# Four conditional layers on one core: first layer rewritten around a one-hot matmul and block-diagonal weights, sine work moved

## The chip, the cores and the metric

One core of a Trainium2 chip runs the whole program. The metric is the device time of one execution in microseconds. Engines are named PE (TensorE), DVE (VectorE), ACT (ScalarE), POOL (GpSimd) and SP (SyncE, which here only issues DMAs). All data are float32 or int32.

## What is computed

The input `x` is [32, 32, 128]: 32 batch rows b, 32 positions s, 128 features. Four layers follow one another:

```
L0: h  = gelu(x @ down_W.T + down_b)                  # 128 -> 32
    h  = h @ expert_W[dom[b]].T + expert_b[dom[b]]    # 32 -> 32, one of 16 experts per b;
                                                      # rows whose dom is out of range keep h
    h  = h + domain_emb[clip(dom[b])]
    x  = layernorm(h @ up_W.T + up_b + x) * g0 + be0  # 32 -> 128
L1: x  = layernorm(gelu(x @ Wi[e[b]] + bi) @ Wo[e[b]] + bo + x) * g1[e] + be1[e]   # 128 -> 512 -> 128, 8 experts
L2: one of three small MLPs by cond[b], residual, layernorm
L3: out = rotation of pairs of features by theta[b], phi[b] (sines and cosines)
```

## The kernel before

The program is written engine by engine; each engine's list is executed in order, and semaphores tie the lists together. So what stands ahead of an instruction on its engine delays it even where the data have nothing to do with each other. The 1024 tokens are 8 tiles of 128 tokens (`NT` = 8), four batch rows to a tile.

Layer 0. PE warms up with identity matmuls (`keep_warm`, L398), transposes the 8 tiles of x into `xT` (L405) and the small weights (L410, L411), makes a rank matmul for the window table (L414), and the down projection as 32 x 512 outputs (L419). The expert weights of each batch row are fetched by an indirect DMA on POOL's queue (`wg`, L1004, 32 rows of 4 KB), and so are the biases. DVE masks them (L724, L732) and transposes them in 32 x 32 blocks (L740). PE then makes one 32 x 32 x 32 matmul for each of the 32 batch rows (L428), DVE adds the bias (L767), and per tile PE sums a residual matmul with the centred identity `center` (L440) and the up projection with `upT_c` (L441) in groups of two tiles (`GROUPS_0`). For each group ACT sums squares (L592), POOL makes the reciprocal root (L1043, L1044), DVE scales (L807), PE transposes back (L454) and ACT applies gamma and beta into `x1T` (L608).

The window table. Batch rows are sorted by their layer 1 expert into `NW` = 14 windows of four rows. DVE computes the table in a chain of small dependent steps (L727 to L800, ending in `win_p`), ACT sends it by a DMA into registers' reach (L601), and every engine loads window columns and experts from it. SP cannot start the `wi_st` loads (L353) before that. In this kernel the chain is interleaved on DVE with the steps of layer 0.

Layer 1. For each window w, POOL gathers four columns of `x1T` into `xs` (L1061), PE makes `up(w)` (L467, 8 matmul instructions), ACT the gelu (L633), PE `down(w)` (L480), DVE `norm_stats` (L840, L841), POOL the reciprocal root (L1068, L1069), DVE `normalize` (L848), PE transposes back (`backT`, L492), and DVE or ACT scatters four columns into `x2T` (L854, L620). `down(w)` waits for `normalize(w-2)` and for `residual(w)` (L835), which DVE issues after `normalize(w-2)`. POOL gathers the first four windows ahead of its loop over reciprocal roots.

The sine work. POOL computes the angles in ten small steps (L1022 to L1032) and ACT evaluates them (L583 to L586) between two changes of its function table (L581, L587), all during layer 0. Nothing needs `trig` before the last stage.

## Time and profile before

| | us |
|---|---|
| median of 3 runs | 85.9 (85.74 to 86.78) |
| the profiled execution | 85.31 |
| its span | 83.5 |
| PE busy | 72.3 |
| DVE / ACT / POOL busy | 49.4 / 49.7 / 44.9 |

The span runs from the first to the last instruction of the profiled execution; its own time is 1.8 us longer. Busy times are sums over the span, and no engine's sum says by itself which one sets the end of a stage. Layer 0 lasts until about 24.3 us, layer 1 from there to 59.0 us, layer 2 to 75.4 us, and the rest is normalisation, rotation and storing.

### The profile page before, as it was taken

What the parts mean: (1) busy time and instruction counts of PE and PEld (TensorE: products, weight loads), DVE (VectorE), ACT (ScalarE), POOL (GpSimd) and SP (SyncE); (2) the same over time, 40 slices, a digit from 0 to 9 for tenths busy, and PEclk for the clock granted to TensorE, in tenths of its full rate; (3) what the DMA queues carried; (4) which work ended last, traced back from release to release, by engine and by line L of the source; (5) the groups of instructions that cost most, each with busy time, mean ns of one, the idle gap of its engine ahead of it and who ended that gap; (6) DMA issues with size and microseconds to landing.
All of it is one profiled execution on the core that took longest, in us unless ns stands there. A gap on an engine that the chain in (4) does not pass through costs nothing.

```text
span 83.5 us, 2199 instructions
## 1 busy us (share of the span) xinstructions
PE 72.3 (87%) x529; PEld 61.1 (73%) x529; DVE 49.4 (59%) x192; ACT 49.7 (59%) x162; POOL 44.9 (54%) x144
## 2 busy tenths in 40 slices
PE   2999899999799999599999999796999999999000
PEld 2973499999599999499999999694544466898000
DVE  0676987714545249468585849475880032759990
ACT  1536935367629665657979697654478563738620
POOL 6679976057447466636666573343085701754830
PEclk9999997599999999999999999999999999999996
DMA  0742899500774856625263500000000000000232
GB/s 7 212 106 33 290 272 307 160 0 0 183 252 99 253 178 167 224 75 139 108 177 132 143 16 0 0 8 0 0 0 0 0 0 0 0 0 0 67 120 69
DMA packets 7726, 7.93 MB, mean 95 GB/s; under 512 B 1439, under 2 KB 4866, under 8 KB 7714
## 3 DMA queue, kind: packets, MB, share of 16 engines
q1 hardware_dynamic: 7382, 7.63, 31.4%
q0 software_dynamic: 112, 0.14, 0.7%
q14 instruction: 8, 0.07, 0.3%
q8 instruction: 4, 0.07, 0.3%
q10 hardware_dynamic: 220, 0.03, 0.2%
HBM read 7.27 MB, written 0.52 MB: 93 GB/s over the span
## 4 chain that ended last, share of the span: by engine, by line
PE 58%; DMA 11%; DVE 11%; issue 5%; SPq 5%; POOL 3%; ACT 2%; DVEq 1%
PE bank L467 11%; PE bank L480 10%; PE bank L518 9%; DMA wg<-in_L_cond_expert_W,dom_idx 5%; DMA wi_st<-in_L_cond_Wi 5%; PE bank L428 5%; PE bank L398 4%; PE bank L440 2%; PE bank L441 2%; PE bank L535 2%; PE bank L523 2%; PE bank L524 2%; DMA dom_i<-in_itok_B 2%; POOL rstd L1044 2%; PE bank L538 2%
## 5 line engine op out<-in xcount | busy, mean ns | idle before, releaser
L633 ACT ACTIVATE hT<-bank,vecT 128x128 f32<-128x128 f32 x56 | 16.1, 375 | 5.7 <-PE bank L467 5.5
L467 PE MATMUL bank<-xs,wi_st 128*128 128x128 f32 x112 | 15.1, 278 | 0.9 <-DMA wi_st<-in_L_cond_Wi 0.9
L480 PE MATMUL bank<-wo,hT 128*128 x112 | 14.9, 276 | 0.0
L467 PEld LDWEIGHTS bank<-xs,wi_st 128*128 128x128 f32 x112 | 13.6, 192 | 1.5 <-DMA wi_st<-in_L_cond_Wi 1.3
L480 PEld LDWEIGHTS bank<-wo,hT 128*128 128x128 f32 x112 | 13.6, 192 | 0.0
L398 PE MATMUL bank<-ident 128*128 128x128 f32 x66 | 10.9, 314 | 1.6 <-POOL ident L987 1.6
L620 ACT ACTIVATE x2T<-bank,vecT 128x32 f32 x28 | 8.4, 376 | 5.5 <-PE bank L492 4.0
L398 PEld LDWEIGHTS bank<-ident 128*128 128x128 f32 x66 | 9.5, 220 | 2.6 <-POOL ident L987 1.6
L1061 POOL COPY xs<-x1T 128x32 f32 x54 | 9.1, 213 | 3.0 <-ACT x1T L608 2.0
L848 DVE TENSOR_SCALAR z<-bank,mv,rstd 128x128 f32<-128x128 f32 x14 | 5.7, 410 | 8.3 <-POOL rstd L1069 6.1
L649 ACT ACTIVATE h<-bank,vecT 128x512 f32<-128x512 f32 x10 | 6.9, 687 | 4.6 <-PE bank L518 2.4
L1068 POOL TENSOR_SCALAR vpe<-mv 128x1 f32<-128x1 f32 x14 | 3.1, 224 | 11.4 <-DVE mv L841 11.4
L1069 POOL TENSOR_TENSOR rstd<-vpe,mhalf 128x1 f32<-128x1 f32 x14 | 8.0, 569 | 1.2
L592 ACT ACTIVATE squares<-bank 128x128 f32<-128x128 f32 x16 | 4.3, 275 | 5.4 <-PE bank L538 2.7
L854 DVE TENSOR_SCALAR x2T<-bank,vecT 128x32 f32 x28 | 6.9, 304 | 0.9 <-issue 0.4
L518 PE MATMUL bank<-x2T,w 128*128 128x512 f32 x16 | 7.3, 597 | 0.1
L1043 POOL TENSOR_SCALAR vpe<-sumsq 128x2 f32<-128x2 f32 (+1 forms) x9 | 1.7, 191 | 10.4 <-ACT squares L592 10.2
L1079 POOL TENSOR_TENSOR h<-h,holds 128x512 f32<-128x512 f32 x4 | 4.4, 1126 | 4.8 <-ACT h L649 4.8
L1044 POOL TENSOR_TENSOR rstd<-vpe,mhalf 128x2 f32<-128x2 f32 (+1 forms) x9 | 6.1, 679 | 0.7
L518 PEld LDWEIGHTS bank<-x2T,w 128*128 128x128 f32 x16 | 3.0, 190 | 3.6 <-issue 3.3
L840 DVE BATCH_NORM_STATS2 st<-bank 128x6 f32<-128x128 f32 x14 | 4.1, 294 | 2.0 <-PE bank L480 1.6
L492 PE MATMUL bank<-ident,z 128*128 128x128 f32 (+1 forms) x16 | 3.9, 276 | 1.4 <-DVE z L848 1.4
(151 smaller groups left out, 137.7 us busy)
## 6 DMA issues: line engine op xcount, KB each, us to landing
wi_st<-in_L_cond_Wi SPq DMA_DIRECT2D x14, 256.0 KB, 2.8
x_tok<-in_x SPq DMA_DIRECT2D x2, 256.0 KB, 3.2
out_x<-y SPq DMA_DIRECT2D x4, 128.0 KB, 1.8
w<-in_L_cond_w_sr SPq DMA_DIRECT2D x1, 128.0 KB, 2.3
w2s<-in_L_cond_w_sr SPq DMA_DIRECT2D x1, 128.0 KB, 2.7
w<-in_L_cond_w_nr SPq DMA_DIRECT2D x1, 64.0 KB, 2.6
w<-in_L_cond_w_tsr SPq DMA_DIRECT2D x1, 64.0 KB, 2.3
w_last<-in_L_cond_w_nr SPq DMA_DIRECT2D x1, 64.0 KB, 2.8
```

The source lines that it names most:

```text
L398: T.matmul(bank[b][:, 0:P], ident[:, :], ident[:, :], start=True, stop=True)
L467: last = T.matmul(up_chunk(w, c), wi_st[:, w % 3, c * P:(c + 1) * P], xs[:, w % NXS, :], start=True, stop=True)
L480: last = T.matmul(o, hT[:, w % 2, c * P:(c + 1) * P], wo[:, bass.ds(e, 1), c, :], start=False, stop=(c == NC1 - 1))
L518: T.matmul(bank[L2_BANK[h, k]][:, :], w1[:, k, :], x2T[:, h * HC:(h + 1) * HC], start=True, stop=True).then_inc(l2_psum, 1)
L620: last = V.activation(x2T[:, bass.ds(c, S)], z1T(v, 1, [j]), ACT.Identity, bias=vecT[:, bass.ds(e + R_BE1, 1)], scale=vecT[:, bass.ds(e + ...
L633: last = V.activation(hT[:, w % 2, c * P:(c + 1) * P], up_chunk(w, c), ACT.Gelu, bias=vecT[:, bass.ds(e * NC1 + (R_BI + c), 1)])
L649: V.activation(dst, bank[L2_BANK[h, k]][:, :], ACT.Gelu, bias=vecT[:, r:r + 1]).then_inc(l2_gelu, 1)
L848: V.tensor_scalar(z1[:, w % LAG, :], bank[6 + w % 2][:, 0:D], mv1[:, w % 2, 0:1], rstd1[:, w % 2, 0:1], ALU.subtract, ALU.mult).then_inc(z ...
L854: last = V.tensor_scalar(x2T[:, bass.ds(c, S)], z1T(w, 0, [j]), vecT[:, bass.ds(e + R_G1, 1)], vecT[:, bass.ds(e + R_BE1, 1)], ALU.mult, A ...
L1044: V.tensor_tensor(rstd[:, ts], vpe[:, ts], mhalf[:, 0:len(group)], ALU.pow).then_inc(rstd_ready, 1)
L1061: last = V.tensor_copy(xs[:, w % NXS, j * S:(j + 1) * S], x1T[:, bass.ds(c, S)])
L1069: V.tensor_tensor(rstd1[:, w % 2, :], vpe1[:, w % 2, :], mhalf[:, 0:1], ALU.pow).then_inc(rstd1_ready, 1)
```

## The change

- The indirect DMAs are gone. All 16 experts' weights are loaded as they lie (`ew`, 16 rows of 4 KB, on ACT's queue, plus two rows for out-of-range indices that DVE fills), and a one-hot matrix `pick` times `ew` gives each batch row's weights in PSUM; a third matmul picks bias plus embedding (`eb`). These three matmuls stand ahead of the transposes of x on PE.
- ACT's queue issues ten DMAs ahead of ACT's first instruction (before: two). On SP the index loads are gone, the bias of the down projection is loaded four times, once for each group of 32 partitions, and the two `wo` loads (1 MB each) are issued after all vector rows, not between them.
- DVE transposes the picked weights straight from PSUM, and DVE and ACT copy them into block-diagonal [128 x 128] weights `w_diag`. The down projection writes four groups of 32 partitions; the expert matmuls are 8 of [128 x 128] x 32 columns, the up projections 2 of [128 x 128] x 512 columns with `up_diag`. Residual matmuls come first, on `xbT`, which is `xT` plus the up bias, added by POOL.
- Groups of layer 0 are two of four tiles (before: four of two). The fillers `GELU_WAIT` and `BIAS_WAIT` of PE are gone, `L0_WAITS` is (2, 6).
- DVE works off the window table without interruption, and both bias additions stand behind it. POOL's list gets fills of `w_diag`, `up_diag` and of the tail of `x1T` (before: on DVE).
- POOL's ten sine steps stand behind the first four gathers and ahead of the loop over reciprocal roots; ACT's evaluation with its two table changes stands behind the last gelu of layer 1, ahead of the last scatters.

The core of the diff:

```diff
 PE
+            pe.wait_ge(pick_ready, 1)
+            pe.wait_ge(ld_ew, 16)
+            pe.wait_ge(ew_rows_ready, 1)
+            picked = pick.rearrange("e g s -> e (g s)")
+            for h in range(2):
+                T.matmul(bank[4 + h][:, :], picked[:, :], ew[:, h * HC:(h + 1) * HC], start=True, stop=True)
+            pe.wait_ge(eb_ready, 1)
+            T.matmul(bank[3][:, 0:A], picked[:, :], eb[:, :], start=True, stop=True).then_inc(wg_psum, 1)
 (transposes of x, small weights, rank matmul as before)
+            for g in range(NG):
+                pe.wait_ge(xT_ready, g // 2 + 1)
+                last = T.matmul(bank[2][g * A:(g + 1) * A, 0:NK * S], downT[:, :],
+                                xT[:, g * NK * S:(g + 1) * NK * S], start=True, stop=True)
+            (center matmuls on xbT for all 8 tiles, after xb_ready)
-            keep_warm(GELU_WAIT, 5)
-                for k in range(HB):
-                    b = h * HB + k
-                    last = T.matmul(bank[4 + h][0:A, k * S:(k + 1) * S], wgT[:, :, b], hid[:, b * S:(b + 1) * S],
+            for k in range(NK):
+                last = T.matmul(bank[3 - k // 4][:, k % 4 * S:(k % 4 + 1) * S], w_diag[:, k, :], hid[:, k * S:(k + 1) * S],
+            pe.wait_ge(up_diag_ready, NG)
             for h in range(2):
                 pe.wait_ge(hid2_ready, h + 1)
+                T.matmul(bank[L0_BANK[h]][:, :], hid2[:, h * P:(h + 1) * P], up_diag.rearrange("p g d -> p (g d)"),
 ACT
+            act.dma_start(dom_i[:, :], everywhere(idx_domain, NE)).then_inc(ld_dom, 16)
+            act.dma_start(ew[2:NE, :], expert_W.rearrange("e o a -> e (o a)")).then_inc(ld_ew, 16)
+            act.dma_start(exp_i[:, :], everywhere(idx_expert, B)).then_inc(ld_exp, 16)
+            act.dma_start(expcol_i[:, :], col(idx_expert)).then_inc(ld_exp, 16)
             act.dma_start(down_rows[:, :], down_W).then_inc(ld_du, 16)
+            act.dma_start(up_rows[:, :, :], up_W[:, None, :].to_broadcast([D, NG, A])
+            act.dma_start(eb[2:NE, :], expert_b).then_inc(ld_eb, 16)
+            act.dma_start(emb[2:NE, :], domain_emb).then_inc(ld_eb, 16)
+            act.dma_start(emb[0:1, :], domain_emb[0:1, :]).then_inc(ld_eb, 16)
+            act.dma_start(emb[1:2, :], domain_emb[E0 - 1:E0, :]).then_inc(ld_eb, 16)
...
+            for g in range(NG):
+                V.activation(up_diag[g * A:(g + 1) * A, g, :], upT[g * A:(g + 1) * A, :], ACT.Identity,
+                             bias=up_mean[g * A:(g + 1) * A, 0:1]).then_inc(up_diag_ready, 1)
+            act.wait_ge(win_ready, 1)
+            act.dma_start(win.rearrange("a (w n) -> a w n", n=WROW), win_p[0:NW, :]).then_inc(ld_win, 16)
 (behind the loop over windows)
+            V.activation(warm[:, 1:2], warm[:, 3:4], ACT.Sin)
+            act.wait_ge(angles_ready, 1)
+            (three activations of Sin into trig)
+            V.activation(warm[:, 2:3], warm[:, 3:4], ACT.Gelu)
             rest = [(v, *old_registers(v)) for v in range(NW - LAG, NW) if slots(v, 1)]
 DVE
+            dve.wait_ge(ld_eb, 64)
+            V.tensor_tensor(eb[:, :], eb[:, :], emb[:, :], ALU.add).then_inc(eb_ready, 1)
+            dve.wait_ge(wg_psum, 1)
+            for h in range(2):
+                V.transpose(wgT[:, h * S // 2:(h + 1) * S // 2, :].rearrange("a o b -> a (o b)"), bank[4 + h][:, :]
+            V.transpose(bsumT[:, :], bank[3][:, 0:A]).then_inc(bsum_ready, 1)
+            for g in range(2):
+                last = V.tensor_copy(w_diag[g * A:(g + 1) * A, :, g * A:(g + 1) * A],
+                                     wgT[g * A:(g + 1) * A, :, 0:NK].rearrange("a o k -> a k o"))
             dve.wait_ge(rank_psum, 1)
             (the whole window table, then)
+            dve.wait_ge(bsum_ready, 1)
+            for h in range(2):
+                add_bias(h)
 POOL
+            V.memset(w_diag[:, :, :], 0.0).then_inc(zeros_ready, 1)
+            V.memset(up_diag[:, :, :], 0.0).then_inc(up_zeros_ready, 1)
+                V.tensor_scalar(xbT[:, h * HC:(h + 1) * HC], xT[:, h * HC:(h + 1) * HC], up_col[:, 0:1], 1.0,
+                                ALU.add, ALU.mult).then_inc(xb_ready, 1)
+            V.memset(x1T[:, PAD:], 0.0).then_inc(pad_ready, 1)
...
             for w in range(NXS):
                 gather(w)
+            pool.wait_ge(ld_bat, 32)
+            (the ten sine steps)
             for w in range(NW):
                 pool.wait_ge(mv1_ready, w + 1)
```

## Rows read from the trace of the kernel before

**Rows 1.** Busy time by stage: us, busy (instructions) per engine, granted clock, DMA share, GB/s.
```profile
14.25:16.90 2.65, 2.65 (x12) 2.65 (x13) 1.89 (x8) 1.38 (x4) 0.00 (x0) 0.50 0.63 170
...
59.00:75.40 16.40, 16.39 (x74) 10.18 (x75) 7.16 (x17) 9.10 (x22) 7.44 (x10) 1.00 0.00 0
75.40:83.50 8.10, 1.76 (x16) 1.57 (x15) 5.83 (x29) 3.77 (x18) 3.48 (x8) 0.90 0.22 66
```

**Rows 2.** Timeline of the start, queue of ACT and PE: start us, us, engine, line, operation.
```profile
1.24 0.44 ACTq L558 DMA_DIRECT2D up_rows<-in_L_cond_up_W  x1
...
4.45 1.11 PE L405 MATMUL bank<-ident,x_tok 128*128 128x128 f32 x4
```

**Rows 3.** DMA issues by line: queue, count, KB each, us from issue to landing.
```profile
dom_i<-in_itok_B SPq DMA_DIRECT2D x1, 0.1 KB, 1.6
...
bat<-in_condB_theta SPq DMA_DIRECT2D x1, 16.0 KB, 4.2
```

**Rows 4.** Timeline of DVE and POOL while POOL fills a tile.
```profile
8.10 0.95 POOL L1015 MEMSET hid<- 128x1024 f32 x1
...
8.21 0.88 DVE L732 TENSOR_SCALAR wg<-wg,dom 32x32 f32<-32x32 f32 x1
...
9.13 1.23 DVE L740 STREAM_TRANSPOSE wgT<-wg 32x1024 f32<-32x1024 f32 x1
```

**Rows 5.** Timeline, first and last step of the window table on DVE.
```profile
7.88 0.21 DVE L727 TENSOR_SCALAR first<-bank,win_place 32x9 f32<-32x9 f32 x1
...
16.12 0.15 DVE L800 TENSOR_TENSOR win_p<-slot,pad_col 32x4 int32<-32x4 f32 x1
```

**Rows 6.** Timeline from the last tiles of layer 0 to the first expert matmul.
```profile
20.06 0.29 ACT L592 ACTIVATE squares<-bank 128x128 f32<-128x128 f32 x1
...
22.01 0.61 DVE L807 TENSOR_SCALAR z<-bank,rstd 128x128 f32<-128x128 f32 x2 [0.33 <-POOL rstd L1044]
...
23.16 0.57 ACT L608 ACTIVATE x1T<-bank,vecT 128x256 f32<-128x256 f32 x1 [0.31 <-PE bank L454]
...
24.36 2.21 PE L467 MATMUL bank<-xs,wi_st 128*128 128x128 f32 x16
```

**Rows 7.** Costliest groups of the page, two of POOL: count, busy us, mean ns, idle before.
```profile
L1079 POOL TENSOR_TENSOR h<-h,holds 128x512 f32<-128x512 f32 x4 | 4.4, 1126 | 4.8 <-ACT h L649 4.8
L1044 POOL TENSOR_TENSOR rstd<-vpe,mhalf 128x2 f32<-128x2 f32 (+1 forms) x9 | 6.1, 679 | 0.7
```

**Rows 8.** Timeline of the sine block, first and last on POOL, table load on ACT.
```profile
10.13 0.29 POOL L1022 TENSOR_TENSOR ang_q<-bat,quad 128x64 f32<-128x64 f32 x1
...
13.22 0.25 POOL L1032 TENSOR_TENSOR ang<-ang,whole 128x32 f32<-128x32 f32 x1
...
13.96 1.28 ACT L587 ACT_TABLE_LOAD   x1
...
15.26 0.20 ACT L587 ACTIVATE warm<-warm 1x1 f32<-1x1 f32 x1
```

**Rows 9.** Timeline of the expert stage, POOL and DVE, with idle time before and its releaser.
```profile
25.66 1.46 POOL L1061 COPY xs<-x1T 128x32 f32 x8 [0.37 <-issue]
...
28.21 0.25 POOL L1068 TENSOR_SCALAR vpe<-mv 128x1 f32<-128x1 f32 x1 [1.10 <-DVE mv L841]
...
29.23 0.41 DVE L848 TENSOR_SCALAR z<-bank,mv,rstd 128x128 f32<-128x128 f32 x1 [1.11 <-POOL rstd L1069]
...
31.34 0.41 DVE L848 TENSOR_SCALAR z<-bank,mv,rstd 128x128 f32<-128x128 f32 x1 [1.08 <-POOL rstd L1069]
...
36.74 0.30 DVE L840 BATCH_NORM_STATS2 st<-bank 128x6 f32<-128x128 f32 x1 [0.60 <-PE bank L480]
```

**Rows 10.** Timeline of ACT at the end of the expert stage.
```profile
52.39 1.16 ACT L633 ACTIVATE hT<-bank,vecT 128x128 f32<-128x128 f32 x4
...
55.09 1.19 ACT L620 ACTIVATE x2T<-bank,vecT 128x32 f32 x4 [1.54 <-issue]
```

**Rows 11.** Chain of waits, the first layer of the third stage: start us, us, what.
```profile
59.01 5.39 PE bank L518 x12
```

More of the change, by code:

```diff
@@ L431, in _ @@
-            keep_warm(BIAS_WAIT, 1)
-            pe.wait_ge(up_ready, 1)
-            pe.wait_ge(center_ready, 1)
+            for g in range(NG):
+                pe.wait_ge(xT_ready, g // 2 + 1)
+                last = T.matmul(bank[2][g * A:(g + 1) * A, 0:NK * S], downT[:, :],
+                                xT[:, g * NK * S:(g + 1) * NK * S], start=True, stop=True)
+            last.then_inc(hid_psum, 1)
+            pe.wait_ge(center_ready, 1)
+            pe.wait_ge(wgT_ready, 2)
+            for h in range(2):
+                pe.wait_ge(xb_ready, h + 1)
+                for t in range(h * HALF, (h + 1) * HALF):
+                    T.matmul(tile0(t), xbT[:, t * P:(t + 1) * P], center[:, :], start=(t < 2), stop=False,
+                             skip_group_check=True)
@@ L597, in _ @@
                 sum_squares(group, tile0)
-                if g == 1:
-                    act.wait_ge(win_ready, 1)
-                    act.dma_start(win.rearrange("a (w n) -> a w n", n=WROW), win_p[0:NW, :]).then_inc(ld_win, 16)
             act.wait_ge(small_psum, 2)
             V.copy(vecT[:, :], bank[6][:, 2 * P:2 * P + NR]).then_inc(small_ready, 1)
-            act.wait_ge(small_ready, 3)
-            for g, group in enumerate(GROUPS_0):
+            act.wait_ge(small_ready, 2)
+            for g in range(len(GROUPS_0)):
                 act.wait_ge(z0T_psum, g + 1)
-                V.activation(x1T[:, group[0] * P:(group[-1] + 1) * P], bank[Z0T_BANK[g]][:, 0:len(group) * P],
+                V.activation(x1T[:, 0:PAD].rearrange("p (j h c) -> p j h c", h=2, c=P)[:, :, g, :], tiles(Z0T_BANK[g]),
                              ACT.Identity, bias=vecT[:, R_BE0:R_BE0 + 1],
@@ L747, in _ @@
-            after(n)
-            n = step(V.tensor_tensor(c_tri[:, :, :], tri[:, :, :], nw_e[:, None, :].to_broadcast([B, E1, E1]),
-                                     ALU.mult))
-            after(bias)
-            bias = step(V.transpose(bsumT[:, :], bsum[:, :]))
-            dve.wait_ge(up_sum_ready, 1)
-            mean = step(V.tensor_scalar(up_mean[:, :], up_sum[:, :], -1.0 / D, None, ALU.mult))
-            after(n)
+            then(V.tensor_reduce(nw_e[:, :], c_nw[:, :, :], AX.X, ALU.add))
@@ L800, in _ @@
             V.tensor_tensor(win_p[:, 0:BT], slot[:, :], pad_col[:, :], ALU.add).then_inc(win_ready, 1)
+            dve.wait_ge(bsum_ready, 1)
+            for h in range(2):
+                add_bias(h)
             for g, group in enumerate(GROUPS_0):
@@ L1028, in _ @@
-            then(V.tensor_scalar(turns[:, :, :], ang[:, :, :], 1 / (4 * HALF_PI), ROUND, ALU.mult, ALU.add))
-            then(V.tensor_scalar(turns[:, :, :], turns[:, :, :], ROUND, None, ALU.subtract))
-            for n, part in enumerate((TWO_PI_HIGH, TWO_PI_LOW)):
-                then(V.tensor_scalar(whole[:, :, :], turns[:, :, :], -part, None, ALU.mult))
-                last = V.tensor_tensor(ang[:, :, :], ang[:, :, :], whole[:, :, :], ALU.add)
-                if n == 0:
-                    then(last)
```

256 lines of the change are left out of this document (124 added, 132 removed).

## Prediction, made before the changed kernel was run

> **What bounds the kernel now.** I read the chain of waits first, then the busy times by stage, then the timeline of each stage. No engine is the bound throughout. In layer 0 (0 to 24.3 us) it is a chain over all engines, in which PE's own speed counts for little. From 59.0 to 75.4 us PE is busy 16.39 of 16.40 us at full clock [rows 1], so whatever moves the start of that stage moves the end of the kernel by as much. Layer 1, between them, looks like PE's stage too, but the timeline of DVE says more. `normalize` of window 1 starts 2.11 us after that of window 0, and DVE sat idle 1.1 us before each, waiting for POOL's reciprocal root; POOL in turn had waited 1.10 us for DVE's statistics [rows 9]. That is a loop of latencies (residual, statistics, root, normalise) with a period of 2.1 us and no reserve. Over the 14 windows DVE is held up by PE alone once for long, 0.60 us before the statistics at 36.74 [rows 9], where PE had waited for a late `wi_st` load. `down(w)` waits for `normalize(w-2)` and `residual(w)`, so what delays this loop delays PE soon after.
>
> **The start.** ACT's queue now issues ten DMAs. One takes 0.44 us [rows 2], so the tenth starts at about 0.8 + 9 x 0.44 = 4.8. From issue to landing the trace has between 1.6 and 4.2 us [rows 3]; the last is a single small row, but it lands in traffic, so I take 2.4 and the bounds 6.4 and 9.0. `eb` lands at 7.2, DVE adds, PE picks the bias: 7.5. The transposes of x stand behind that on PE and start at 7.6 where they started at 4.45 [rows 2]. The picks of `ew` themselves, two of 512 columns, lie before that and cost nothing: 12 instructions of two matmuls each took 5.39 us for six such matmuls [rows 11], 0.90 each, 4.0 to 5.8 here; were `ew` later than 5.4, it would push the rest. Eight transposes of x and the two small ones take 2.2 us at the rate of the row (four in 1.1); the rank matmul follows at 9.8. ACT's table load moves behind its issues too and is over by 6.5, before the first copy of `xT`.
>
> **DVE's chain.** The two transposes of the picked weights are half the size of the old one (1.23 us for 1024 columns [rows 4]): 7.5 to 8.8, the biases to 9.0, two copies into `w_diag` to 9.9. Then the window table, 25 instructions. In the old kernel it ran from 7.88 to 16.27 [rows 5], but 4.0 us of that were steps of layer 0 and waits for PE; summed from one step to the next without these it is 4.4 us. Undisturbed it would end at 14.3.
>
> It will not be undisturbed. While POOL filled `hid2` (8.10 to 9.05), a DVE `tensor_scalar` of 32 elements a partition took 0.88 us and ended at 9.09, with POOL's fill [rows 4]; the transpose that ran beside the next fill did not suffer. So DVE's `tensor_scalar` and copies wait for a running POOL instruction. New on POOL are two additions of 128 x 512 (`xbT`), from 9.4 to about 11.4, and the fill of 1792 columns of `x1T`, moved there from DVE. The old trace has no such addition. Its bounds are half the fill of 1024 columns, 0.5 us [rows 4], and the two-input multiply of 512 columns, 1.13 us [rows 7]; I take 0.8. The fill costs 0.95 x 1792 / 1024 = 1.7 us, about 12.0 to 13.6. I count 0.7 us lost at the second `w_diag` copy, 0.5 at the next steps, and 1.0 where `c_w` meets the fill: 2.1 in all, bounds 0 and 3.5. The table is done at 16.4.
>
> Both bias additions stand behind the table. PE has long made its eight expert matmuls (hid at 11.3 after ACT's gelu, residual matmuls to 13.1, expert matmuls to 15.0, all hidden under DVE's chain; without DVE's losses PE would be the later one, at about 15.0). The addition ends at 16.75, and the wide matmuls at 17.65 and 18.55 (0.90 each).
>
> **The groups of four.** Squares are 0.29 us a tile [rows 6], so 1.0 to 1.1 us a group: 18.7 and 19.8. The root of two columns takes 0.68 us [rows 7]; four cost between that and 1.36, I take 0.9, with `vpe` 1.2: 19.9 and 21.1. Scaling is 0.61 for two tiles [rows 6], 1.2 for four: 22.3. Four transposes 1.1: 23.4. `x1T` of 512 columns 0.65 for the 0.57 of 256 [rows 6]. From the start of that step to the first expert matmul it took 1.2 [rows 6], now 1.25: layer 1 starts at 24.65 instead of 24.36. **Term 1: +0.3 us**, bounds -1.6 (no lock, early landings) and +2.5.
>
> What the change saves in layer 0 is real: the gather (landing at 7.2), 64 short expert matmuls, and half speed of PE's clock from 14.25 to 16.90, where the granted clock was 0.50, that is 1.2 of 2.4 GHz [rows 1]. The late start, the table in front of the additions and the coarser groups take it back.
>
> **SP's queue.** With `wo` behind all vector rows, `wi_st` could wait behind `wo`; its three first loads start once the window table has landed, near 19, and `up(0)` is not before 24. Hidden, with 2 us of cover. Five more small issues at 0.44 lie earlier and cost nothing.
>
> **POOL's sine steps.** They run from 10.13 to 13.47 in the old kernel, 3.34 us, under other work [rows 8]. Now they stand between the gathers, which ended at 27.12, and the root of window 0, which began at 28.21 [rows 9]. So that root comes 27.12 + 3.34 - 28.21 = 2.25 us later. Behind it wait `normalize(0)`, `residual(2)`, `down(2)` and the whole loop, which has a period of 2.1 and cannot catch up. PE's stall at the `wi_st` load gives back DVE's 0.60 us idle at 36.74. **Term 2: +1.65 us**; bounds +0.35 (if PE and not the loop sets the pace, the two PE waits for `wi_st`, 1.3 us, and 0.35 of slack swallow the rest) and +2.25.
>
> **ACT's sine block.** Its last gelu ends at 52.39 + 1.16 = 53.55 [rows 10]. The block is two table loads of 1.28, two dummies of 0.20 [rows 8] and three sines of about 0.2: 3.5 us, to 57.05. ACT's scatter of window 11 (1.19 [rows 10], then from 55.09) ends at 58.3, two of half the size follow, and x2T is complete at 59.7 instead of 58.9; PE's next stage, at 59.01 before, follows it. The register loads of 1.54 us that ACT showed as idle [rows 10] now hide under the block. **Term 3: +0.75 us**, bounds 0 and +1.5. The first ACTIVATE behind the load at 13.96 + 1.28 starts at 15.26 [rows 8], 0.02 us after it.
>
> The Trainium skill's page "ScalarE: Activation LUTs", section "What ACT_TABLE_LOAD costs", gives each switch a drain of about 1.38 us on top of 1.28, so 2.66. By that rule, an estimate from the page, the block would be 2.7 us longer and the result near 91. The row with 0.02 us between load and next activation speaks against it, and I give it 1 in 50 (inside the late case below).
>
> **Sum.** 85.3 + 0.3 + 1.65 + 0.75 = 88.0 against the profiled execution. That one is the fastest of those shown (the median is 85.9, 0.6 above it), so against the median I put 88.4.
>
> **Rivals.**
> - *No lock, layer 0 gains* (not slower): small `tensor_scalar` steps do not wait for POOL. For it: of the steps in the old chain only one shows the wait alone, the others merely ended with it. The table is then done at 14.3 and PE's expert matmuls, at 15.0, decide; term 1 becomes -1.1, the time 87.0, within 2%. The deciding point is win_ready before 15. Chance 0.22.
> - *PE sets the pace of layer 1*: then term 2 is 0.35 and the time 87.1. Against it: the period of 2.11 with both engines waiting for each other [rows 9]. Chance 0.10.
> - *Both, with landings at 6.4*: 85.3 - 1.6 + 0.35 + 0.3, about 84.4, or less if ACT's block finds more cover: faster at the edge. Chance 0.06.
> - *Late*: PE's clock drops in the thinned layer 0, or `eb` lands at 9. In the old trace the clock was at half when PE had done short expert matmuls for 3 us, yet after the last matmuls it averaged 0.90 over 8.10 us with only 1.76 us of work [rows 1]. Idle stretches here are 1.8 and 2.6 us. Half clock would double 1.8 us of wide matmuls or the last transposes and first window: +1.5, 89.9. Chance 0.12.
>
> Forecast 0.50: the three terms as above. The range goes from 86.1 to 90.2: below lie the last case of gains and part of the two before it. A measurement of this kernel tells about 2% from no change. Slower by over 2% (above 87.6): most of the forecast and the late case, 0.58; within: 0.35; faster: 0.07.
>
> **What would show it.** The first transpose of x near 7.6; `win_p` on DVE near 16.4 with a `tensor_scalar` ending together with POOL's fill; `up(0)` near 24.6; POOL's root of window 0 directly behind the sine steps, and DVE's normalise still every 2.1 us; ACT's scatter of window 11 directly behind a table load, ending after DVE's scatters. I am wrong if layer 1 starts before 23, if the interval from `up(0)` to the third stage stays at 34.6 us, or if PE's clock is at half where I have it full.

## The result: slower by 6.3%, where 2.9% was forecast

| | before | after |
|---|---|---|
| median, us | 86.34 (85.74 to 87.73, 4 runs) | 91.24 (90.97 to 93.15, 4 runs) |
| ratio | | 1.063 (95% interval 1.057 to 1.069) |
| profiled execution, us | 85.31 (span 83.5) | 90.97 (span 89.2) |
| PE / DVE / ACT / POOL busy, us | 72.3 / 49.4 / 49.7 / 44.9 | 71.4 / 49.5 / 50.1 / 43.2 |

Executions more than 1.5% above the fastest of their kernel are left out of ratios and intervals; where too few remain, no ratio is given. The time lies above the forecast's range (86.1 to 90.2). The engines' sums have hardly moved, so the 5.7 us are waits and order. The timeline divides them at four milestones, all in us from the start of the profiled execution:

| | before | after | change | forecast |
|---|---|---|---|---|
| first transpose of x | 4.45 | 9.62 | +5.17 | +3.15 |
| `x1T` complete (term 1) | 23.73 | 26.94 | +3.21 | +0.3 |
| first `normalize` | 29.23 | 34.61 | +5.38, so +2.17 more | +2.25 more |
| last `normalize` | 57.28 | 61.88 | +4.60, so 0.78 less | 0.60 less |
| third stage starts | 59.01 | 64.65 | +5.64, so +1.04 more (term 3) | +0.75 more |

From there to the end both take the same: 24.5 us. Terms 2 and 3 came nearly as forecast, with +1.39 (2.17 less 0.78) and +1.04; term 1 was ten times its size. (`normalize` scales a window of layer 1 on DVE; `x1T` is the output of layer 0.)

**The start.** The chain of waits of the kernel after (start, duration, what) shows who holds the transposes of x (L421).

```profile
0.78 0.63 ACTq L573
...
5.15 3.66 DMA emb<-in_L_cond_domain_emb
8.83 0.19 DVE eb L759
9.06 0.63 PE bank L416 x2
9.70 1.05 PE bank L421 x4
```

The chain begins on ACT's queue, ten DMAs long. The tenth is a single row of `emb`, issued at 5.15 (4.8 forecast) and landed 3.66 us later (2.4 forecast, from the 1.6 to 4.2 of [rows 3]). After it the bias pick takes 0.63 at half clock.

PE had nothing to do meanwhile. The windows of PE in the same kernel: stretch, its length, PE busy (instructions), granted clock, DMA share, GB/s.

```profile
6.00:8.00 2.00, 1.01 (x3) 1.00 0.07 11
8.00:10.00 2.00, 0.94 (x4) 0.59 0.15 28
10.00:12.00 2.00, 2.00 (x10) 0.50 0.17 33
12.00:14.00 2.00, 2.00 (x13) 0.50 1.01 285
14.00:16.00 2.00, 2.00 (x13) 0.70 1.05 289
...
24.00:26.00 2.00, 1.82 (x13) 0.86 0.82 248
26.00:28.00 2.00, 2.00 (x11) 0.50 0.05 14
```

The granted clock is the fourth figure. In PE's idle time from 7.0 to 9.06 it falls to 0.50, 1.2 of 2.4 GHz, and stays there until about 15; after the idle 20.8 to 23.9 again from 25.5.

**The lock.** DVE, POOL and one group of PE of the kernel after, 12.9 to 18.5 us:

```profile
12.96 0.73 POOL L1033 TENSOR_SCALAR xbT<-xT,up_col 128x512 f32<-128x512 f32 x1 [0.54 <-ACT xT L590]
13.13 0.57 DVE L781 TENSOR_SCALAR n_left<-n_e,win_place 32x8 f32<-32x8 f32 x1
...
14.18 1.59 POOL L1043 MEMSET x1T<- 128x1792 f32 x1
14.34 1.45 DVE L786 TENSOR_SCALAR c_w<-cw,iota_p 32x8 f32<-32x8 f32 x1
...
16.40 1.87 PE L452 MATMUL bank<-hid,w_diag 128*128 128x32 f32 x16
...
18.30 0.15 DVE L814 TENSOR_TENSOR win_p<-slot,pad_col 32x4 int32<-32x4 f32 x1
```

The last line is the table's last step. `c_w` has 8 elements a partition and takes 1.45 us; it ends at 15.79, where POOL's fill ends at 15.77, as the step of [rows 4] did. `n_left` ends at 13.70 with the addition to `xbT`, at 13.69. The expert matmuls (L452) end at 18.27, the table at 18.45.

**The groups of four**, from the first root to layer 1:

```profile
21.59 1.04 POOL L1050 TENSOR_TENSOR rstd<-vpe,mhalf 128x4 f32<-128x4 f32 x1
...
22.73 1.13 DVE L824 TENSOR_SCALAR z<-bank,rstd 128x128 f32<-128x128 f32 x4 [3.87 <-POOL rstd L1050]
...
24.02 1.12 DVE L824 TENSOR_SCALAR z<-bank,rstd 128x128 f32<-128x128 f32 x4 [0.15 <-POOL rstd L1050]
...
26.16 0.78 ACT L632 ACTIVATE x1T<-bank,vecT 128x512 f32<-128x512 f32 x1 [0.71 <-PE bank L470]
```

Against [rows 6] each step is longer and starts only when four tiles are there.

**POOL's sine steps and the loop behind them**, POOL and DVE:

```profile
30.21 0.29 POOL L1074 TENSOR_TENSOR ang_q<-bat,quad 128x64 f32<-128x64 f32 x1
...
33.28 0.25 POOL L1084 TENSOR_TENSOR ang<-ang,whole 128x32 f32<-128x32 f32 x1
33.61 0.23 POOL L1091 TENSOR_SCALAR vpe<-mv 128x1 f32<-128x1 f32 x1
```

```profile
34.61 0.41 DVE L865 TENSOR_SCALAR z<-bank,mv,rstd 128x128 f32<-128x128 f32 x1 [2.44 <-POOL rstd L1092]
...
36.72 0.41 DVE L865 TENSOR_SCALAR z<-bank,mv,rstd 128x128 f32<-128x128 f32 x1 [1.08 <-POOL rstd L1092]
```

The root of window 0 follows the angle steps without a gap, and the period is 2.11 us as before [rows 9].

**ACT's sine block:**

```profile
57.04 1.15 ACT L657 ACTIVATE hT<-bank,vecT 128x128 f32<-128x128 f32 x4
58.21 1.28 ACT L664 ACT_TABLE_LOAD   x1
59.51 0.20 ACT L664 ACTIVATE warm<-warm 1x1 f32<-1x1 f32 x1
...
62.06 2.49 ACT L644 ACTIVATE x2T<-bank,vecT 128x32 f32 x8 [0.51 <-PE bank L508]
```

The scatter of window 11 starts 3.87 us after the last gelu's end at 58.19 and runs into those of the last two windows.

### The profile page after: what moved, and what is told of

It reads as the page before. It is cut to its first block, busy times and chain, and to the rows that moved or that the text cites. A ratio compares the mean times of both kernels' runs of the same rounds, so it can differ in the third digit from the quotient of the medians.

```text
span 89.2 us, 2074 instructions
## 1 busy us (share of the span) xinstructions
PE 71.4 (80%) x461; PEld 58.5 (66%) x461; DVE 49.5 (55%) x191; ACT 50.1 (56%) x164; POOL 43.2 (48%) x143
## 4 chain that ended last, share of the span: by engine, by line
PE 46%; DVE 13%; POOL 8%; issue 8%; ACT 7%; ACTq 6%; DMA 4%; POOLq 2%; DVEq 1%
PE bank L496 9%; PE bank L483 8%; PE bank L534 8%; DMA emb<-in_L_cond_domain_emb 4%; POOL rstd L1050 2%; PE bank L421 2%; ACT squares L620 2%; PE bank L551 2%; PE bank L493 2%; PE bank L539 2%; PE bank L540 2%; POOL xs L1067 2%; POOLq L287 2%; PE bank L554 2%; PE bank L552 2%
## 5 line engine op out<-in xcount | busy, mean ns | idle before, releaser
L405 PE MATMUL bank<-ident 128*128 128x128 f32 x48 | 9.0, 354 | 1.6 <-POOL ident L1005 1.6
L405 PEld LDWEIGHTS bank<-ident 128*128 128x128 f32 x48 | 8.2, 262 | 1.7 <-POOL ident L1005 1.6
L1049 POOL TENSOR_SCALAR vpe<-sumsq 128x2 f32<-128x2 f32 (+2 forms) x7 | 1.3, 193 | 11.9 <-ACT squares L620 11.9
L1050 POOL TENSOR_TENSOR rstd<-vpe,mhalf 128x2 f32<-128x2 f32 (+2 forms) x7 | 5.4, 768 | 0.6
```

Source lines behind the costliest of these rows:

```text
L405: T.matmul(bank[b][:, 0:P], ident[:, :], ident[:, :], start=True, stop=True)
L1050: V.tensor_tensor(rstd[:, ts], vpe[:, ts], mhalf[:, 0:len(group)], ALU.pow).then_inc(rstd_ready, 1)
```

## The experiments

Eighteen kernels, each an edit of the kernel before or of the changed one; the later ones join several edits. Times are compared with runs of the kernel before on the same chip. `x1T` means the moment at which `x1T` is complete in the profiled execution.

### Terms 2 and 3: the sine work

**old_sines_moved.** The kernel before, with both pieces of sine work moved to the places that the change gives them.

```diff
 POOL, behind the first four gathers
+            (ten angle steps), last.then_inc(angles_ready, 1)
 ACT, behind the loop over windows
+            (Sin dummy, three sines, Gelu dummy)
```

> The kernel before with the two sine blocks alone moved (POOL's ten steps behind the first four gathers, ACT's block behind the last gelu); layer 0 untouched. Theory, from the two traces: the blocks cost 1.4 us on POOL (root of window 0 late by 2.2, 0.7 given back where DVE waited for PE) plus 1.0 on ACT, so 2.4 us over the kernel before: ratio 1.028, window 0 normalised at about 31.4 instead of 29.2, third stage at about 61.4. Rival, the blocks are hidden and all 5.6 us of the change lie in layer 0: ratio 1.00 to 1.005. Second rival, they cost what is missing from my prediction, 4 us or more: ratio 1.05.

Median 89.98, ratio 1.048 (1.042 to 1.055). From `x1T` to the first `normalize` 7.68 us (before 5.50), from there to the last 27.35 (28.05), from there to the third stage 2.73 (1.73): the three changes +2.18, -0.70 and +1.00 are those of the whole change (+2.17, -0.78, +1.04). The theory had 2.4 us and a ratio of 1.028; the other 2.16 us lie ahead of `x1T`, where nothing was added and two pieces of work were taken out. PE's down projection (L419), the same four matmuls of 512 columns at the same place, took 3.62 us here and 1.90 in the kernel before:

```profile
7.00 0.34 PE L414 MATMUL bank<-before,ones 32*32 32x41 f32 x2
7.27 3.62 PE L419 MATMUL bank<-xT,downT 128*32 128x512 f32 x4
```

That is PE at half speed until about 10.8 instead of about 7, the first sign that PE's speed at the start differs between kernels. Whether it makes the whole 2.16 us, and why it came late here, no run shows.

**old_act_block_moved.** ACT's block alone.

```diff
 ACT, behind the loop over windows
+            (Sin dummy, three sines, Gelu dummy)
```

> The kernel before with only ACT's sine block behind the last gelu; POOL's steps stay early. Theory: window 0 is normalised at 29.2 as before, ACT's scatter of window 11 ends 2.3 us later than before and the third stage starts 1.0 us later: ratio 1.012. Rival, PE and DVE cover ACT there: ratio 1.00. Rival, the table switches cost a drain each: 3.7 us later, ratio 1.04.

88.66 median, the fastest 87.17, beside a median of 85.86 of the kernel before. In the profile, taken on the execution of 87.17, all before the last `normalize` is within 0.9 us, and from there to the third stage it is 2.73 us as in the run above: term 3 is ACT's block by itself. The other three executions (88.57 to 89.88) lie far above the 1.0 us that theory and profile have; what they lost is not on record.

```profile
53.24 1.15 ACT L625 ACTIVATE hT<-bank,vecT 128x128 f32<-128x128 f32 x4
54.41 1.28 ACT L631 ACT_TABLE_LOAD   x1
...
58.27 1.72 ACT L612 ACTIVATE x2T<-bank,vecT 128x32 f32 x6 [0.51 <-PE bank L492]
```

**pool_sines_early** and **both_sines_early.** The changed kernel, with the angle steps ahead of the additions to `xbT`, then with ACT's two table changes back in layer 0 as well.

```diff
 POOL
+            (quad selects, ten angle steps)
             def add_up_bias(h):
 ACT (second run alone)
+            (Sin dummy, three sines) behind the squares and the copy of vecT, ahead of the gammas
+            (Gelu dummy) behind the gammas
```

> The changed kernel with POOL's ten sine steps ahead of the two additions on xT, where POOL idles for 6 us; ACT's block stays behind the last gelu. Theory: the root of window 0 comes 1.2 us earlier against up(0), which itself is late by PE's fillers, and 1.0 to 1.4 us reach the end: 90.0, ratio 1.045. Rival, PE's late start of up(0) (its fillers at half clock) takes the place of POOL's steps: 0.5 us or less.

> As pool_sines_early, and ACT's block taken from behind the last gelu: its Sin half between the last squares and the gammas of layer 0, its return to the gelu table behind the last of these, where ACT waited 2.3 and 2.5 us. Theory: another 1.0 us off, 89.0, ratio 1.033, and the scatter of window 11 ends within 1.5 us of the last gelu. Rival, ACT's block now delays x1T by as much: no gain over pool_sines_early.

pool_sines_early: 90.82 median, ratio 1.044 (1.034 to 1.054), against 1.063 for the whole change. From `x1T` to the first `normalize` it takes 6.27 instead of 7.67, so most of the steps' cost leaves the path, but 0.74 of that is lost again, because the stall at the late `wi_st` load no longer swallows it. `x1T` stays at 27.04 (26.94). both_sines_early: 89.29 median, its fastest execution 87.88; last `normalize` to third stage 1.74 us, as in the kernel before, and from `x1T` to the last `normalize` 33.97 (34.94 in the changed kernel, 33.55 before). So term 3 goes whole when the work goes back, and of term 2's 1.39 us 0.42 are left.

**old_residual_ahead.** Does DVE's order hold the loop of 2.1 us? The kernel before, with `residual(w+1)` issued ahead of the wait for the root.

```diff
-                residual(w, e_next)
+            residual(0, e_next); residual(1, window_expert(ENG.DVE, 1))
+                (in the loop) residual(w + 1, e_next) ahead of normalize(w - 1)
```

> The kernel before with one thing moved: DVE makes the residual of window w+1 while it waits for POOL's root of window w-1, and not behind that window's normalise. Theory, layer 1 is paced by the loop of latencies over DVE and POOL (2.1 us a window against PE's 2.01): the loop loses the residual's 0.2 to 0.3 us, falls to 1.85 to 1.9, PE sets the pace throughout, and the third stage starts 0.5 to 0.9 us earlier: 85.2, ratio 0.990 to 0.994. Rival, PE sets the pace anyway and the loop only follows it: 1.00, with normalise still every 2.1 us after 47 us.

Ratio 1.003 (0.998 to 1.009) in 12 runs: nothing. DVE's idle time ahead of the first `normalize`s shrank from 1.1 to about 0.5 us, but most steps from one to the next fell only from 2.09 or 2.11 to between 2.04 and 2.10, and the expected gain of half a microsecond was wrong. One reason stands in the chain of waits of the kernel before:

```profile
30.64 3.86 DMA wi_st<-in_L_cond_Wi
34.50 0.04 issue
34.54 1.16 PE bank L467 x8
```

It reaches the later windows through SP's issues and this load, not through the loop; behind the load PE takes 2.01 us a window (36.81 to 38.82), hardly less than the loop. In old_residual_ahead the load landed at 35.55, 1.05 later with `x1T` 0.59 later, and the step of `normalize` across the stall was 3.54 instead of 2.79. So what the loop gains ahead of the load is lost again in waiting for it.

### Term 1: the parts of layer 0

**fill_early.** POOL's fill of the tail of `x1T` ahead of everything.

```diff
             V.memset(up_diag[:, :, :], 0.0).then_inc(up_zeros_ready, 1)
+            V.memset(x1T[:, PAD:], 0.0).then_inc(pad_ready, 1)
```

> The changed kernel with POOL's fill of the tail of x1T moved ahead of its first wait (to about 5.2 to 6.8 us), nothing else. Theory, the shared lock: the step c_w, 1.45 us beside that fill, takes 0.2, the table ends at 17.2 instead of 18.45, and 1.2 us of it reach the end if PE's eight expert matmuls are done (they end at 18.3, so half or less: 0.3 to 0.6 us): 90.5, ratio 1.057. Rival, c_w waits for something else: it still takes over 1 us and the time stays 91.2.

```profile
5.16 1.58 POOL L1029 MEMSET x1T<- 128x1792 f32 x1
```

```profile
14.46 0.22 DVE L786 TENSOR_SCALAR c_w<-cw,iota_p 32x8 f32<-32x8 f32 x1
```

90.9 median, ratio 1.051 (1.043 to 1.059), an interval that just touches the changed kernel's. `c_w` takes 0.22 instead of 1.45, the table's last step comes at 17.25 instead of 18.30 and `x1T` at 25.87 instead of 26.94. This meeting costs the 1.0 us that it was given, and all of it reaches `x1T`; the profiled execution is 0.87 shorter, where 0.3 to 0.6 was expected. PE's expert matmuls end at 18.09, and only the second bias addition waits for them (0.50 us). The rows fit what the Trainium skill's page "SBUF — State Buffer" states in the section "Who interferes with whom": a `tensor_scalar` on DVE can take the port pair that it shares with GpSimd, and whoever holds the pair blocks the other for the whole instruction. The two rows of 1.45 and 0.22 us agree.

**old_groups_of_four.** The kernel before with two groups of four tiles.

```diff
-GROUPS_0 = ((0, 1), (2, 3), (4, 5), (6, 7))
+GROUPS_0 = ((0, 1, 2, 3), (4, 5, 6, 7))
```

> The kernel before with layer 0 normalised in two groups of four tiles instead of four of two, nothing else of the change. Theory, each of squares, root and scaling is a longer step before the next engine may start: x1T complete 0.8 to 1.3 us later, ratio 1.01 to 1.015. Rival, the fewer fixed costs pay for it (two roots of four columns instead of four of two): within 0.3 us.

The fillers between the groups go with them (`L0_WAITS` (2, 6) for (2, 2, 2, 6)), as in the change. Ratio 1.017 (1.006 to 1.029); `x1T` 25.12 instead of 23.73. The coarser groups cost 1.4 us here. In the changed kernel groups of two weren't tried, so their price there is open.

**x_before_picks.** Transposes of x and rank matmul ahead of the picks.

```diff
-            (picks)
             (transposes of x, small weights, rank matmul)
+            (picks)
```

> The changed kernel with the transposes of x, the small weights and the rank matmul ahead of the three pick matmuls on PE. Theory, the change loses 2 us because everything on PE stands behind the bias rows that land at 8.8: x transposed from 4.5 on, the rank matmul off DVE's path, DVE's window table from 11.0 to 11.5 instead of 12.55, PE active where its clock fell at 8.4; x1T complete 1.2 to 2.0 us earlier, total 89.3 to 90.0, ratio to the kernel before 1.04 to 1.05. Rival, DVE's own chain from the bias rows sets the table's end anyway: within 0.5 us of the changed kernel (1.06).

93.93 median, its fastest execution 92.39: slower still, and neither theory had that. x starts at 4.32, but PE then waits until 6.92 for `up_rows`, and the picks of the weights run at half speed, 3.78 us for four matmuls from 8.69. The block weights come later than in the changed kernel, and `x1T` is complete at 28.41.

**bias_rows_first.** The bias and embedding rows ahead on ACT's queue.

```diff
+            (eb and emb: four dma_start, their addition on DVE too) ahead of exp_i, expcol_i, down_rows, up_rows
```

> The changed kernel with the four loads of expert bias and embedding rows issued third to sixth on ACT's queue, and DVE's addition of them ahead of the index work. Theory, the place in the queue makes them late: they land at 5.5 to 6.5 instead of 8.8, x is transposed 2 us earlier, the total falls by 1.0 to 2.0 us: 89.3 to 90.2, ratio 1.035 to 1.045. Rival, the landing is set by the traffic and not by the place (3.7 us from issue to landing whatever the place) and the index rows and small weights become late instead: 0.5 us or less.

Ratio 1.059 (1.048 to 1.070), not to be told from the changed kernel's. DVE adds the rows at 5.99 instead of 8.83, 2.8 us earlier, but the transposes of x start at 8.96, only 0.66 earlier, and `x1T` is complete at 26.36, 0.58 earlier. PE's picks took 3.75 us where the changed kernel shows 1.95:

```profile
5.02 3.75 PE L414 MATMUL bank<-ew,pick 18*128 18x512 f32 x4 [0.48 <-issue]
8.56 0.47 PE L416 MATMUL bank<-eb,pick 18*128 18x32 f32 x2
8.96 1.11 PE L421 MATMUL bank<-ident,x_tok 128*128 128x128 f32 x4
```

**fillers_on_pe.** Identity matmuls into PE's gaps.

```diff
+            keep_warm(8, 2)
             pe.wait_ge(eb_ready, 1)
+            keep_warm(12, 2)
             (wait for z0, second transposes)
```

> The changed kernel with identity matmuls as fillers in PE's two idle stretches: 8 behind the picks of the weights, while the bias rows land, and 12 behind the transposed vector rows, while roots and scaling run. Nothing waits for them but PE's own list. Theory, half clock costs 1.4 us ahead of x1T: granted clock 1.0 from 8 to 16 and from 25 on, rank matmul 0.7 to 1.0 us earlier, last transposes 0.4 us shorter, total 1.0 to 1.4 us less than the changed kernel: about 90.0, ratio 1.045. Rival, the clock lies beside the path (DVE and the landings set the pace): granted clock full but within 0.4 us, ratio 1.06.

92.72 median, the fastest two executions 91.66 and 91.98: no gain.

```profile
9.45 0.66 PE L422 MATMUL bank<-ident,x_tok 128*128 128x128 f32 x4
...
17.80 3.02 PE L461 MATMUL bank<-up_diag,hid 128*128 128x512 f32 x4 [1.83 <-DVE hid L794]
```

Four transposes took 0.66 us instead of 1.12 and the rank matmul came 1.3 us earlier. PE was then done early with its share, idled from 16 to 17.8 behind DVE's table, and its clock fell just for the wide matmuls, 3.02 us instead of 1.95. Of the 1.0 us that the table came earlier (last step at 17.28) 0.58 reached `x1T`, at 26.36. The loss of the profiled execution, 0.7 us against the changed kernel's, lies far behind: from the last `normalize` to the end it took 28.5 us instead of 27.3, with a granted clock of 0.74 from 61.4 to 64.6 and 0.95 in the third stage, where the changed kernel has 1.00.

### Putting repairs together

**four_repairs** joins fill_early, bias_rows_first, both_sines_early and old_residual_ahead in the changed kernel; **four_repairs_fillers** adds fillers on PE and puts each bias addition inside the table.

```diff
 (the four edits above)
 DVE, second run alone
+            add_bias(0), add_bias(1) between the last steps of the table
```

> The changed kernel with four repairs together: POOL's fill moved early, the bias rows first in ACT's queue, both sine blocks out of layer 1, and the residual a window ahead. Theory, the parts add: against the changed kernel 1.0 (fill) + 0.7 (rows) + 1.4 and 1.0 (sines) + 0.5 (residual) = 4.6 us, so about 86.6, ratio 1.005. Rival, the repairs overlap, since PE's half clock takes the place of what is removed: ratio 1.02 or more.

> As four_repairs, with fillers on PE (4 behind the picks of the weights, 12 behind the transposed vector rows) and both bias additions of layer 0 inside the window table. Theory, where half clock on PE is what still holds layer 0 back: granted clock 1.0 up to the first expert matmul and another 0.8 to 1.2 us off: 85.6, ratio 0.99 to 1.0. Rival, the clock falls elsewhere instead, as it did with the fillers alone: no gain over four_repairs.

Ratios 1.047 (1.034 to 1.059) and 1.045 (1.035 to 1.055), far from 1.005. The theory that the repairs add is false. The angle steps wait for `bat`, which lands at 9.35, end at 13.03 and push the additions to `xbT` to 13.13; the center matmuls behind these start at 13.97 and run at half speed (0.22 us each), the table's last step is at 16.75, but the wide matmuls start at 19.08, behind PE's expert matmuls:

```profile
13.13 1.36 POOL L1056 TENSOR_SCALAR xbT<-xT,up_col 128x512 f32<-128x512 f32 x2
...
13.97 3.56 PE L445 MATMUL bank<-center,xbT 128*128 128x128 f32 x16 [0.74 <-POOL xbT L1056]
```

`x1T` is complete at 27.83, and from there to the third stage it takes 34.94 us, less than the 35.28 of the kernel before: all that is left of the loss lies in layer 0. In the second run the bias additions inside the table make it wait for PE instead: its last step is at 20.12, `x1T` at 27.97.

### Is it the landing or PE's clock?

**bias_pick_behind** takes the wait for the late rows away: the bias pick stands behind the rank matmul, and DVE adds the rows and transposes the biases behind the transposes of the weights. **bias_pick_behind_fill_early** adds the early fill, **late_pick_fill_sines** the early sine work to both, with ACT's block where both_sines_early has it and not where the expectation puts it.

```diff
             for h in range(2):
                 last = T.matmul(bank[4 + h][:, :], picked[:, :], ew[:, h * HC:(h + 1) * HC], start=True, stop=True)
+            last.then_inc(wg_psum, 1)
-            pe.wait_ge(eb_ready, 1)
-            T.matmul(bank[3][:, 0:A], picked[:, :], eb[:, :], start=True, stop=True).then_inc(wg_psum, 1)
             (transposes of x, rank matmul)
+            pe.wait_ge(eb_ready, 1)
+            T.matmul(bank[3][:, 0:A], picked[:, :], eb[:, :], start=True, stop=True).then_inc(wg_psum, 1)
```

> The changed kernel, with only the bias pick (the one matmul that waits for the late bias and embedding rows) moved behind the transposes of x and the rank matmul; the two picks of the weights stay ahead. DVE adds the rows and transposes the biases behind the transposes of the weights. Theory L (the late landing of those rows, not the one-hot picks or the clock, is what term 1 missed): the transposes of x start right behind the weights' picks, near 7.1 instead of 9.6, the table's last step moves from 18.3 to about 16.1, x1T is complete near 24.7 instead of 26.9, and the kernel gains 2.2 us, ratio 1.037. Rival C (PE's clock): x starts near 7.1 as well, but the steps of PE up to the rank matmul run at half clock and the table's last step gains under 1.2 us; ratio 1.050 to 1.060. Rival D (DVE or POOL decides, by their copies, additions and fills): the table starts by 2 us earlier but meets POOL's additions in other places; gain 1 to 1.5.

> As the run before, and POOL's fill of the tail of x1T moved ahead of the additions to xbT (near 5 us). Theory L with the lock: the gain of 2.2 us and the 1.0 us of the earlier fill add, x1T complete near 23.7, which is the old kernel's 23.7, so that only terms 2 and 3 are left: about 88.3 us, ratio 1.028. Rival: the two hide each other, since with an early table PE's expert matmuls decide when hid2 is there: 2.4 us in all, ratio 1.035.

> As the run before, and POOL's angle steps and ACT's sine block back in layer 0 (POOL: ahead of the additions to xbT; ACT: the first table load behind the copies of hid, the second behind the send of the table). If the terms add, x1T is complete near 24.2 and the third stage starts near 60.0 instead of 64.65: 86.6 us, ratio 1.005. Rival: as in the run with four repairs, the angle steps push the additions and with them PE's residual matmuls into a half clock stretch; x1T then is complete near 26.5 and the ratio is 1.035 or more.

92.76, 92.37 and 90.56 us; ratios of the last two 1.069 (1.054 to 1.083) and 1.045 (1.035 to 1.055). Theory L, that the landing is what was missed, fails for the time: it had a ratio of 1.037, about 89.0 us, and the four executions took 90.62 and 92.74 to 92.91. The profiled one is that of 92.91; in it and in the next run's (92.70) `x1T` comes at 27.20 and 27.12, later than in the changed kernel. What the shortest one looked like is not on record. PE of bias_pick_behind:

```profile
5.06 3.75 PE L414 MATMUL bank<-ew,pick 18*128 18x512 f32 x4 [0.52 <-issue]
8.74 1.11 PE L420 MATMUL bank<-ident,x_tok 128*128 128x128 f32 x4
...
13.12 3.78 PE L447 MATMUL bank<-center,xbT 128*128 128x128 f32 x16
16.70 2.07 PE L454 MATMUL bank<-hid,w_diag 128*128 128x32 f32 x16
18.60 1.96 PE L462 MATMUL bank<-up_diag,hid 128*128 128x512 f32 x4
```

There is no gap between 8.74 and 20.5. The picks take 3.75 us, so x starts only 0.9 earlier; the center matmuls take 3.78 (2.66 in the kernel after), and the bias additions behind the table, whose last step is at 17.40, wait for the expert matmuls of PE, which end at 18.77. PE has become the bound of layer 0 in this execution. With the early fill the table's last step is at 16.52, and `x1T` stays where it was: the rival of that run had the reason right and its gain of 2.4 us wrong. late_pick_fill_sines, profiled in its longest execution (92.97; the others 89.45 to 91.35), has the wide matmuls at 3.76 us and `x1T` at 30.51. One line of each profile, the four pick matmuls (duration in ns, least, median and most), first the kernel after, then bias_pick_behind:

```profile
L414 PE MATMUL bank<-ew,pick x4: 587/588/663, 5.1 to 6.4; 18*128 18x512 f32 x4
```

```profile
L414 PE MATMUL bank<-ew,pick x4: 1052/1052/1185, 5.1 to 7.8; 18*128 18x512 f32 x4
```

**longer_warm_up**, **pick_behind_longer_warm_up** and **pick_behind_fill_warm_throughout** ask whether more work at the start brings the clock up: 8 identity matmuls instead of 6, alone, with the bias pick behind, and with the early fill and fillers behind the wide matmuls as well.

```diff
-WARM_UP = 6
+WARM_UP = 8
```

> The changed kernel with 8 identity matmuls at the start instead of 6 (2.93 us of PE work before the picks become about 3.9, without a gap ahead of the picks). In the profiles so far the four matmuls of the weights' picks took 587 ns each in four kernels and 1052 in others, with the same code up to there. Theory W (work without a gap at the start makes the clock rise before the picks): the picks take 587 ns each; as the wait for eb hides them here either way, x still starts near 9.6 and the time stays within 0.5 us of the changed kernel: ratio 1.055 to 1.065. Rival (the rise does not depend on it): some of the picks at 1052 ns, no change of time either.

> The bias pick behind the transposes of x, as in bias_pick_behind, and 8 identity matmuls at the start. In bias_pick_behind PE ran at half clock from the picks (1052 ns each) to the center matmuls (3.78 us for 16) and the gain was lost there. Theory W: the picks take 587 ns each and end near 7.5, x starts near 7.5, the rank matmul near 9.2, the table's last step comes near 16, x1T is complete near 24.8, ratio 1.035. Rival (the late rise stays, as PE's work is the same otherwise): x near 9.3, nothing gained, ratio 1.06 to 1.08.

> As the run before, with POOL's fill of the tail of x1T moved early, and 12 identity matmuls on PE behind the wide matmuls, where it idles 3 us before the second transposes. Theory W: table's last step near 15, PE's expert matmuls near 15.5, x1T complete near 23.8, and first expert matmul directly after it: 88.3 us, ratio 1.028. Rival: PE at half clock somewhere between 5 and 19 takes 2 us or more of it back: ratio over 1.045.

91.87, 93.19 and 90.93 us; ratios 1.082 (1.066 to 1.099), 1.097 (1.083 to 1.110) and 1.066 (1.045 to 1.088). `x1T` at 27.23, 27.49 and 26.41. Theory W is false: with the longer start the picks took 588 ns in the first and 1056 in the other two. The second kernel repeats the loss of bias_pick_behind, with x at 9.03. In the third the second transposes and the first window are at full clock, which brings `up(0)` from 28.48 to 27.04, and yet the center matmuls (3.50 us) and the expert matmuls behind them hold `hid2` until 18.6. No version of the changed kernel came near the kernel before: the lowest medians are 89.29 to 89.52.

## Why the prediction was wrong

Direction, place of the three terms and two of their sizes held; the size of term 1 did not.

**Term 1, +0.3 forecast, +3.21 measured: the failed step.** It was a sum over a chain, and the chain was the right one: the last emb row, eb, bias pick, transposes of x, rank, table, bias additions, wide matmuls, groups of four. Taken link by link it missed at two of three:
- *"I take 2.4"* for the landing of the last row. It took 3.66, behind an issue 0.35 later, and from there to the transposes of x it was 0.81 instead of 0.4, with the bias pick at half clock (0.63). Together they start 2.0 us later than forecast (9.62, not 7.6). The row for a far larger transfer in traffic, 4.2 [rows 3], was the near one, and the price was drawn toward the small transfer's 1.6 instead. The prediction calls 4.2 the most in that trace, but one row of the same view has more:

```profile
bat<-in_condB_phi SPq DMA_DIRECT2D x1, 16.0 KB, 4.7
```

- From the start of x to the end of the table 8.83 us, forecast 8.8. The sum held, in part by luck. The lock is real, and `n_left` and `c_w` lost 0.35 and 1.2 by it; but the 0.7 counted for the second `w_diag` copy did not come, since that copy had begun at 11.46, before POOL's addition at 11.54 (in fillers_on_pe, where the addition began first, at 10.91, the copy took 0.79 instead of 0.38). In its place stood 0.69 us of waiting for the rank matmul on PE, whose transposes ran at the half speed that [rows 2] already had. The prediction had no such wait.
- From the end of the table to `x1T` 8.49 us, forecast 7.65. No single step missed by much: from the first wide matmul to the squares 1.14 (0.90), the first group's squares 1.35 (1.05), `vpe` and root 1.31 and 1.30 (1.2 each), `x1T` 0.78 (0.65), against which the last transposes gave back 0.1. Small optimistic prices gave 0.85 us.

So 2.0 + 0.0 + 0.85 = 2.9 is the miss. That is where the time went in this trace. It is not what each cause would give back: with the late landing taken away `x1T` came 0.6 earlier in bias_rows_first and no earlier in bias_pick_behind, while in both profiles the picks ran at half speed and PE took the place of the landing. Already in this trace its expert matmuls end at 18.27 and the table at 18.45, though fill_early still gained 1.07 there; with PE at half speed up to the center matmuls it is the later. The prediction named *"PE's clock drops in the thinned layer 0, or `eb` lands at 9"* as one late case of 1.5 us; both came at once, and the last of its own signs of being wrong, the clock at half where it had it full, with them. The runs show two parts of the 3.21 with a price of their own, the fill at 1.0 us, which the forecast had, and, on the old kernel, the groups of four at 1.4. How landing and clock share the miss stays open, as no profiled execution had an early landing with a full clock.

**Term 2, +1.65 forecast, +1.39 measured.** The delay of the first root, 2.25 by the sum, is 2.17; the stall given back is 0.78 instead of 0.60. old_sines_moved has the same two numbers, 2.18 and 0.70. The rival that PE sets the pace is out for this term: it had +0.35, and the first `normalize`s come every 2.11 us, where PE behind the stall of the kernel before made a window in 2.01. The two lie close, though, and the loop as the prediction wrote it has a wrong member: with `residual` taken out of it in old_residual_ahead the steps stayed at 2.04 to 2.10.

**Term 3, +0.75 forecast, +1.04 measured**, and +1.00 in both old kernels with the block moved. The scatter waits 3.87 us, 3.5 forecast. The missing 0.4 is the step *"now hide under the block"*: between the end of the last dummy at 61.55 and the scatter at 62.06 ACT still idles 0.51 us, behind loads of its registers in the chain of waits, and this part wasn't hidden. The forecast of a drain at each table change, which the Trainium skill's page "ScalarE: Activation LUTs" has in the section "What ACT_TABLE_LOAD costs", is out: in the row at 58.21 the load takes 1.28 us and the next ACTIVATE starts at 59.51, 0.02 after it. That the time came out near its 91 is chance; the microseconds are in term 1.

**The hidden things** held: `wi_st` was issued at 21.1 (19 forecast), and PE waited for it nowhere in layer 1 (0.9 us before). `keep_warm` at half clock, 2.77 us against 1.50 in the kernel before, delayed `up(0)` to 28.48 beside POOL's chain, which was later anyway.

**The range** was too narrow by its own bounds: term 1 went to +2.5 with a landing at 9.0, and with the other two terms as forecast that is 90.6 on the median, above the 90.2 given.

## What to carry to other kernels

When a rewrite puts a one-row load ahead of everything else on the tensor engine, price it at the slowest landing in the trace, and price every later instruction of the emptied stretch at half clock too; a bound reached by one of them is not passed by mending the other. Work that nothing needs until the end belongs under a stage with slack, and "later" is not that place: the same ten steps moved `x1T` by 0.1 us in layer 0 (pool_sines_early) and cost 1.4 us ahead of a loop without reserve. Before an optimisation is called a sum of repairs, find the second-latest input of the join; here PE's matmuls ended 0.2 us before DVE's table.

## What was not expected of the hardware

- **The same opening of a program meets PE at two speeds.** In fourteen profiled kernels the picks of the weights are the first work behind the identity matmuls. In seven of them (the changed kernel, fill_early, fillers_on_pe, both with early sines, four_repairs_fillers, longer_warm_up) a pick matmul took 587 or 588 ns, in seven (bias_rows_first, four_repairs and all with the pick behind) 1052 to 1056. It may not be fixed by the kernel alone, though only one execution of each was profiled: the four of bias_pick_behind took 90.62 us at a mean granted clock of 0.91 and 92.74 to 92.91 at 0.95, and of the changed kernel 90.97 to 91.28 at 0.93 and 93.15 at 0.949. In pick_behind_longer_warm_up all four lay at 93.0 to 93.3. Why the clock rises early or late was not found; eight identity matmuls instead of six did not decide it.
- **The clock row can be wrong at the start.** The profile shows a granted clock of 1.00 from 4 to 20 us in bias_pick_behind, while 16 center matmuls took 3.78 us, which took 2.05 in fillers_on_pe. In these traces the row before its first change doesn't tell the speed; the durations do. That can be why a higher mean granted clock stands beside the longer time above.
- **A faster PE can lose part of its gain.** In fillers_on_pe full clock in 7 to 16 us made PE idle 1.83 us ahead of the wide matmuls, which then took 3.02 us instead of 1.95, and 0.6 of 1.0 us was left at `x1T`.
